# Recurrent layers ordered over three units, and decay arguments by one product with a block diagonal

**Profiler page.** How to read it: one execution, slowest core, us unless ns; L and a number is a source line. 1 busy time by engine, 2 the same in 40 slices (tenths; PEclk the granted TensorE clock), 3 DMA queues, 4 the chain that set the end, 5 groups by cost and what they waited for, 6 DMA issues and landing times. The chain is left out here.

```text
span 1010.9 us, 17671 instructions
## 1 busy us (share of the span) xinstructions
PE 795.7 (79%) x6019; PEld 511.1 (51%) x6093; DVE 689.5 (68%) x1779; ACT 462.3 (46%) x783; POOL 260.3 (26%) x234
## 2 busy tenths in 40 slices
PE   2577888777877788877897537999978989886697
PEld 2463555445554455544654334555544555555454
DVE  2768978777788877888787666555455665744554
ACT  2256465654666645665566111222325655552221
POOL 1323534432244223432334260000430202001000
PEclk7688999989999899899998757999969999996799
DMA  5500000000000000000000000000000000000001
GB/s 164 119 2 1 1 2 1 2 1 2 1 2 1 1 3 2 1 1 1 2 1 2 1 0 1 0 0 0 1 1 2 2 1 3 1 2 1 0 1 41
DMA packets 21773, 9.30 MB, mean 9 GB/s; under 512 B 13197, under 2 KB 20906, under 8 KB 21690
## 3 DMA queue, kind: packets, MB, share of 16 engines
q1 hardware_dynamic: 19178, 7.41, 2.9%
q10 hardware_dynamic: 2512, 0.79, 0.3%
HBM read 7.15 MB, written 1.05 MB: 8 GB/s over the span
## 5 line engine op out<-in xcount | busy, mean ns | idle before, releaser
L1064 DVE TENSOR_TENSOR eb<-eb,Gs 128x512 f32<-128x512 f32 x128 | 92.6, 725 | 44.7 <-ACT eb L827 23.1
L1922 DVE TENSOR_REDUCE mx<-bank 128x2 f32<-128x512 f32 x128 | 83.8, 687 | 56.6 <-PE bank L1782 56.6
L505 PE MATMUL bank<-hnT,wi 128*128 128x512 f32 x192 | 107.5, 659 | 10.4 <-DVE cv L1036 9.1
L1036 DVE SCALAR_TENSOR_TENSOR cv<-bank,pla,cv 128x510 f32<-128x510 f32 x144 | 107.0, 744 | 3.4
L611 PE MATMUL bank<-eb,dtx 128*32 128x128 f32 x1024 | 56.9, 296 | 60.6 <-DVE eb L1064 60.4
L827 ACT ACTIVATE eb<-bank 128x512 f32<-128x512 f32 x128 | 74.8, 599 | 57.3 <-PE bank L599 48.6
L1782 PE MATMUL bank<-km,q 32*128 32x256 f32 x512 | 77.6, 419 | 21.0 <-ACT Pt L1875 14.0
L1875 ACT ACTIVATE Pt<-bank 128x512 f32<-128x512 f32 x128 | 69.5, 595 | 52.8 <-PE bank L1796 52.7
L1408 ACT ACTIVATE f_sg<-bank 128x512 f32<-128x512 f32 x56 | 33.3, 598 | 130.0 <-PE bank L1330 129.9
L1483 DVE TENSOR_TENSOR f_it<-f_sg,bank 128x512 f32<-128x512 f32 x56 | 38.5, 687 | 74.1 <-PE bank L1330 59.6
L611 PEld LDWEIGHTS bank<-eb,dtx 128*32 128x32 f32 x1024 | 20.6, 110 | 133.3 <-DVE eb L1064 101.7
(11 more groups left out here) (241 smaller groups left out, 1684.2 us busy)
## 6 DMA issues: line engine op xcount, KB each, us to landing
wi_all<-in_W_in SPq DMA_DIRECT2D x1, 1164.0 KB, 10.8
x_tok<-in_x SPq DMA_DIRECT2D x4, 256.0 KB, 14.1
out_x<-x_tok SPq DMA_DIRECT2D x1, 1024.0 KB, 4.5
wo_all<-in_W_out SPq DMA_DIRECT2D x1, 512.0 KB, 9.2
moe_gate<-in_gate SPq DMA_DIRECT2D x1, 512.0 KB
moe_up<-in_up SPq DMA_DIRECT2D x1, 512.0 KB
moe_down<-in_down SPq DMA_DIRECT2D x1, 512.0 KB
wi_all<-in_W_in SPq DMA_DIRECT2D x1, 388.0 KB, 5.6
```

The lines of the kernel that those rows point to most:

```text
L505: pe.matmul(bk[:], wi[:, off:off + P], hnT[:], start=True, stop=True).then_inc(w, 1)
L1036: ins = V.scalar_tensor_tensor(acc[:, :, s:], src[:, :, :SEQ - s], pla[:, j:j + 1], acc[:, :, s:], ALU.mult, ALU.add)
L1064: V.tensor_tensor(eb[q][:], eb[q][:], Gs[p][:, c, None, :].to_broadcast([P, 4, CHUNK]), ALU.mult).then_inc(s_M, 1)
L1922: V.tensor_reduce(mx[s][:, :, col], PN[H % NB][:].rearrange("p (c t) -> p c t", c=2), AX.X, ALU.max).then_inc(n_r[H % NB], 1)
```

**Timings so far.**

| what | before |
|---|---|
| time, median of 3 | 1017.67 us |
| the profiled execution's time | 1012.57 us |
| its span | 1010.9 us |
| TensorE matmul busy | 795.7 us (79%) |
| VectorE busy | 689.5 us (68%) |
| ScalarE busy | 462.3 us (46%) |
| GpSimd busy | 260.3 us (26%) |
| decay products with `selh`, TensorE | 512 of 235 ns |
| convolution taps, VectorE | 144 of 744 ns |
| product with Gs, VectorE | 128 of 725 ns |

**Reference program.**

```python
# 4 layers, D_MODEL 128, D_INNER 256, 8 heads of 32, D_STATE 128, convolution of 4 taps
for l in range(N_LAYER):
    h = h + _mamba2_layer(_rmsnorm(h, block_norm_w[l]), W_in[l], ...)

def _mamba2_layer(h, Wi, cw, cb, dtb, Alog, Dh, gw, Wo):
    z, xBC, dt = jnp.split(h @ Wi, [D_INNER, D_INNER + CONV_DIM], axis=-1)
    xp = jnp.pad(xBC, ((0, 0), (D_CONV - 1, 0), (0, 0)))
    xBC = jax.nn.silu(cb + sum((xp[:, k:k + L, :] * cw[:, k] for k in range(D_CONV))))
    xs, Bm, Cm = jnp.split(xBC, [D_INNER, D_INNER + D_STATE], axis=-1)
    dt = jax.nn.softplus(dt + dtb)
    dA = jnp.exp(dt * -jnp.exp(Alog))
    # scan: hs = hs * dA_t + (dt_t * x_t) B_t ; y_t = hs . C_t
    y = ys + Dh * xs
    y = _rmsnorm(y * jax.nn.silu(z), gw)
    return y @ Wo
```

**Patch.** There are two parts. First, the decay arguments of a turn take two products in place of six. `cTs` has in its rows the three bfloat16 parts of the running sums, and now also rows of ones from row 32 on. The right side `cdiag` has `negsel` in its rows below 32, and in rows 32 to 55 a block diagonal over the heads, which eight DMAs per unit write from the transposed sums. Second, the loop over layers is written out, and each step works on the eight turns of unit n, on n+1 (projections 1 and 2, z, silu, transposes, G), on n+2 (transposed input, dt, softplus, running sums, projections 3 and 0) and on the end of n-1. `eb` has four buffers in place of two. The decay arguments run five turns ahead, in place of two. The layers' weights are scaled once, on GpSimd, in place of once a layer on VectorE. The loads of the weights of later stages are spread between the steps.

```diff
         def decay...
-            at(pe, pd_r[q], 5 - q, n, pd_turn(i) + FREE)
+            need(pe, pd_r[q], D // 2)
             bk = PDk[q]
             pe.matmul(bk[:], identb[:], maskneg[:].rearrange("p h t -> p (h t)"), start=True, stop=False)
-            for r in range(4):
-                pe.matmul(bk[:, r * P:(r + 1) * P], selh[:, 4 * q + r, :], cTs[p][:, cs],
-                          start=False, stop=False, skip_group_check=True)
-            ins = pe.matmul(bk[:], cTs[p][:, cs], negsel[:, 4 * q:4 * q + 4, :].rearrange("k h t -> k (h t)"),
+            if i == 0:
+                pe.wait_ge(s_diag[n % 2], 16 * HEADS * (n // 2 + 1))
+            ins = pe.matmul(bk[:], cTs[n % 2][0:ROWS, cs],
+                            cdiag[n % 2][:, c, 4 * q:4 * q + 4, :].rearrange("k h t -> k (h t)"),
                             start=False, stop=True)
             ins.then_inc(pd_w[q], 1)
...
+        def diagonal(m):
+            p = m % 2
+            sp.wait_ge(pm_r, TURN_M["cT", m] + 1)
...
+            for h in range(HEADS):
+                sp.dma_start(cdiag[p][ONE + h:ONE + PARTS * HEADS:HEADS, :, h, :],
+                             cTs[p][h:PARTS * HEADS:HEADS, :].rearrange("k (c t) -> k c t", c=UC)
+                             ).then_inc(s_diag[p], 16)
...
+        # TensorE
+        for n in range(-2, STEPS + 1):
+            a, b, c, d = there(n - 1), there(n), there(n + 1), there(n + 2)
             for i in range(8):
                 if i == 0:
+                    if b:
+                        S(n)
+                    if c:
+                        xproj(n + 1, 1)
+                elif i == 1:
+                    if c:
+                        xproj(n + 1, 2)
+                    if b:
+                        Einter(n)
+                elif i == 2:
+                    if c:
                         zproj(n + 1, 0)
+                    if b:
+                        inter(n)
+                elif i == 3:
+                    if c:
                         zproj(n + 1, 1)
+                    if a:
+                        sumsq(n - 1)
+                elif i == 4 and a:
+                    outp(n - 1)
+                elif i == 5 and c:
+                    xturn(n + 1, 0)
+                    xturn(n + 1, 1)
+                elif i == 6 and c:
+                    bturn(n + 1)
+                    G(n + 1)
+                elif i == 7 and d and n > -2:
+                    xproj(n + 2, 3)
+                    xproj(n + 2, 0)
+                if b:
+                    y(8 * n + i)
+                decay(8 * n + i + 5)
+                if i == 0 and d:
+                    hT(n + 2)
+                elif i == 1 and d:
+                    dt(n + 2)
...
+                elif i == 4 and d:
+                    cum(n + 2)
+                elif i == 6 and d:
+                    cTr(n + 2)
...
+        # ScalarE
+        for n in range(-2, STEPS + 1):
+            E(8 * n + 3)
+            Scopy(n)
+            E(8 * n + 4)
+            tap(n + 1, 1)
+            hnT_copy(n + 2)
+            Eint(n)
+            E(8 * n + 5)
+            tap(n + 1, 2)
+            expv(n + 2)
+            square(n - 1)
+            E(8 * n + 6)
+            silus(n + 1)
+            E(8 * n + 7)
+            E(8 * n + 8)
+            Btok_copy(n + 1)
+            E(8 * n + 9)
+            Gs_copy(n + 1)
+            expd(n + 2)
+            tap(n + 2, 3)
+            tap(n + 2, 0)
+            E(8 * n + 10)
...
+        # VectorE
+        for n in range(-2, STEPS + 1):
             for i in range(8):
+                if b:
+                    M(8 * n + i)
+                if i == 0 and a:
+                    gate(n - 1)
+                elif i == 1:
+                        taps(n + 1, 1)
+                elif i == 2:
+                        dt_bias_add(n + 2)
+                        taps(n + 1, 2)
+                elif i == 3:
+                        yinter(n)
+                        softplus(n + 2)
+                elif i == 4 and a:
+                    meansq(n - 1)
+                elif i == 5:
+                        residual(n - 1)
+                        split(n + 2)
+                elif i == 6:
+                        dtx_(n + 1)
+                        squares(n + 3)
+                elif i == 7:
+                        taps(n + 2, 0)
+                        cT_copy(n + 2)
+                        normal(n + 3)
```

More of the change, by code:

```diff
@@ L145, in mamba @@
     cT = [sb(f"cT{i}", [P, BATCH]) for i in range(2)]
[L146 to L151, removed]
+    wmods = sb("wmods", [P, 2 * 6 * P])
+    wmod = [wmods[:, i * 6 * P:(i + 1) * 6 * P].rearrange("p (j d) -> p j d", j=6) for i in range(2)]
     h_tok = sb("h_tok", [P, CHUNKS, DM])
@@ L168, in mamba @@
     va = [sb(f"va{i}", [P, UC * HEADS]) for i in range(8)]
-    dts = sb("dts", [P, UC, HEADS])
+    dts = [sb(f"dts{p}", [P, UC, HEADS]) for p in range(2)]
     av = sb("av", [P, UC * HEADS])
@@ L207, in mamba, with layer, rows_of, there @@
         sem(f"s_{n}") for n in "yt yo g gsq ssq ms2 rs2 fin finr".split())
[L209 to L219, removed]
+    dchS, dchG = sem("dchS"), sem("dchG")
+    def layer(m):
+        return m // UNITS
+    def rows_of(m):
+        return slice(m % UNITS * UC, (m % UNITS + 1) * UC)
+    def there(m):
+        return 0 <= m < STEPS
+    TURN_A, TURN_G, TURN_M = {}, {}, {}
+    def claim(table, kind, m):
+        if there(m):
+            table[kind, m] = len(table) + (2 if table is TURN_A else 0)
+    for n in range(-2, STEPS + 1):
+        claim(TURN_A, "x1", n + 1)
+        claim(TURN_A, "hT", n + 2)
+        claim(TURN_A, "x2", n + 1)
+        if n == -2:
+            claim(TURN_A, "x3", 0)
+            claim(TURN_A, "x0", 0)
+        for kind in ("z0", "z1", "xt0", "xt1", "bt"):
+            claim(TURN_A, kind, n + 1)
+        if n > -2:
+            claim(TURN_A, "x3", n + 2)
+            claim(TURN_A, "x0", n + 2)
+        for kind, m in (("S", n), ("E", n), ("inter", n), ("out", n - 1), ("G", n + 1)):
+            claim(TURN_G, kind, m)
+        for kind, m in (("dt", n + 2), ("ssq", n - 1), ("cum", n + 2), ("cT", n + 2)):
+            claim(TURN_M, kind, m)
+    def turn_a(kind, m):
+        t = TURN_A[kind, m]
+        return PA[t % 2], pa_w[t % 2], pa_r[t % 2], t // 2
     lnv = sb("lnv", [P, CHUNKS])
@@ L360, in A2, with taps @@
             ins.then_inc(s_dtxd, 1)
[L362 to L366, removed]
+        def taps(m):
+            _, _, free, t = turn_a("x3", m)
+            g.wait_ge(free, t + 1)
+            acc = cv[3][:].rearrange("p (b t) -> p b t", b=2)
             for s in (1, 2, 3):
-                t = prod[k][s - 1][:].rearrange("p (b t) -> p b t", b=2)
+                t = prod[s - 1][:].rearrange("p (b t) -> p b t", b=2)
@@ L369, in taps, with gate @@
                 ins = nc.gpsimd.tensor_tensor(acc[:, :, s:], acc[:, :, s:], t[:, :, :SEQ - s], ALU.add)
                 if s < 3:
-                    cG.link(ins)
+                    ch.link(ins)
                 else:
                     ins.then_inc(s_gt, 1)
[L375 to L384, removed]
+        def gate(n):
+            yt = yts[n % 2]
+            g.wait_ge(s_yt, n + 1)
@@ L396, in step @@
[L396 to L406, removed]
+            g.wait_ge(s_yo, n + 1)
+            for kind in ("z0", "z1"):
+                _, _, free, t = turn_a(kind, n)
+                g.wait_ge(free, t + 1)
+            nc.gpsimd.tensor_tensor(yt[:], yt[:], sz[n % 2][:], ALU.mult).then_inc(s_g, 1)
@@ L412, in finish, with weights @@
             nc.gpsimd.tensor_tensor(fr[:, own], fs[:, own], mhalf[:, 0:UC], ALU.pow).then_inc(s_finr, 1)
-        cG = Chain(g, dchG, 2 * len(GTAPS))
+        def weights():
+            g.wait_ge(s_ld, 32)
+            g.wait_ge(s_par, 1)
+            for l in range(1, LAYERS):
+                nc.gpsimd.tensor_scalar(wi_all[:, l, :], wi_all[:, l, :], par[:, l, PBN:PBN + 1], None, ALU.mult)
+            for l in range(LAYERS):
+                for q in range(2):
+                    ins = nc.gpsimd.tensor_scalar(wo_all[:, l, q, :], wo_all[:, l, q, :],
+                                                  par[:, l, PGW + q:PGW + q + 1], None, ALU.mult)
+            ins.then_inc(s_wb, 1)
         start_rstd(0, slice(0, UC))
         start_rstd(1, slice(UC, CHUNKS))
-        A(0)
+        root(0)
         masks()
[L419 to L433, removed]
+        for n in range(-2, STEPS + 1):
+            if there(n + 1):
+                taps(n + 1)
+            if there(n - 1):
+                gate(n - 1)
+                root2(n - 1)
+                if n - 1 >= STEPS - UNITS:
+                    finish(n - 1 - (STEPS - UNITS))
+            if there(n + 1):
+                decayed(n + 1)
+            if there(n + 3):
+                root(n + 3)
+            if n == -1:
+                weights()
+            if n == 0:
+                later_constants()
     @block.tensor
@@ L531, in cTr, with xturn, bturn @@
```

(146 more changed lines are left out.)

641 lines of the change are left out of this document (254 added, 387 removed).

**After the run.** New time over old: 1.0896, so slower.

The kernel became slower: 1108.61 us (median of 4 runs, 1107.82 to 1115.76) against 1018.63 us for the kernel before beside it. The ratio is 1.0896, 95% interval 1.0845 to 1.0946. The forecast was 1041 us with a range of 990 to 1068: the right side, at about a quarter of the size. One of the five executions of a later run, with the dt products moved, was in a slower state (1107.7 us at a granted clock of 0.81, the four others 1082.9 to 1088.0), and its profile is of that one, so only its time is used.

What follows compares the result with a forecast made beforehand. VectorE was the bound: 26.3 us of work plus 7.1 idle in two round trips, 33.4 at most, about 32.6 us a unit against 31.0. Sixteen units give +26 us, so 1041 us, range 990 to 1068.

Steps and rivals of the forecast that it cites:

- +26 us for the order: Recurrent stage: a unit takes about 32.6 us, 1.6 more than now; sixteen units give +26 us.
- 33.4 less 0.5: Recurrent stage: a unit of 33.4 us at most, less 0.5 for scaling gone and shorter port waits, given as about 32.6.
- The pipeline makes VectorE wait out two round trips: Recurrent unit: VectorE idles 2.4 us before the dt bias add and 4.7 us before the taps of group 0.
- TensorE's durations are those of the kernel before: Round trips on TensorE: a projection was taken at 1.02 us and the dt products at 1.05 us.
- Two products in place of six save 3 us of TensorE a unit: Eight decay turns: each loses four products of 128 columns, 0.39 us, about 3 us of TensorE per unit.
- DMA work is small and has time: Recurrent unit: the DMA work is small and has half a unit of time.
- None of VectorE's work gets shorter but for 0.5 us of scaling and port waits: VectorE in a unit: no large operation gets shorter; scaling gone and shorter port waits take off 0.5 us.
- Fill and drain are nearly nothing: Start and end of the sixteen units: filling and draining the pipeline adds nearly nothing.

**Why the prediction was right in its direction and wrong in its size.**

The main cause. Of the 95 us that the profiled execution grew, 65 lie in twelve units of the steady loop. About 42 of these are TensorE's granted clock, which fell to 0.50 (1.2 GHz) in every unit, for some 14 to 17 us of its 37.5, around two stretches of up to 2.6 us in which TensorE stood idle. With spare products in those idle stretches and nothing else changed, the clock over twelve units went from 0.80 to 0.97, twelve units from 450.4 to 408.6 us, and the kernel from 1108.6 to 1067.1 us. The block diagonal's product on 64 rows took part in it: widened to all 128 rows, the kernel took 1069.0 us at a clock of 0.89. These two gains are read as the same 40 us and not added, since both bring the clock up and come down to a unit of 34 us; no run has both. Another 23 us of the twelve units are put down to the new order, at a clock that hardly falls, and 33 us are the later first unit.

Against that the forecast had +26 us for the order, and nothing for either the clock or the first unit. So its error of some 70 us is two terms, the clock (42) and the first unit (33), less 3 us that the order cost under its forecast and 3 us that the last units gave back. That the order's own part came so near, 1.9 us a unit against the forecast's 1.6, is in part luck: its waits were larger than forecast and VectorE's work was smaller, as told below. The forecast's sum slips as well: 33.4 less 0.5 is 32.9 us a unit and not 32.6, so its own terms give +30 us.

Point by point:

- *The pipeline makes VectorE wait out two round trips: for the dt products, which stand on TensorE behind a projection that waits for VectorE's taps, and for the taps of group 0, which stand behind G, a projection and ScalarE's products.* Right, and the trips are the ones named. Forecast were idle times of 2.4 us for the dt products and 4.7 us for the taps of group 0. Measured with the clock kept up by the spare products: 2.8 and 3.9 us. A further 1.4 us ahead of the taps of group 1 was missed: ScalarE's accumulator stands behind an exponential that waits for the unit's first output product, and this one waits for VectorE's gate. Missed too were about 1.4 us for the output projection ahead of the residual, 0.4 us for the running sums and 0.8 us without a name: 10.7 us idle a unit in all, where the forecast had 7.1.
- *TensorE's durations are those of the kernel before.* This step failed, and it is the largest part of the error. It took 1.02 us for a projection and 1.05 us for the dt products, from a stretch with the clock at 1.00. After the change they took 2.08 and 1.87 us in this trip, as the clock was 0.50 from about 318 to 328 us of the trace, so that the wait was 5.5 us and not 2.4. The trips themselves make the idle stretches ahead of the fall: a wait of VectorE for TensorE has its counterpart, TensorE waiting for VectorE. The Trainium skill, in "TensorE: Matmul & The Clock Gate", Part 1, names a cold state of 1.2 GHz and a warm one of 2.4 GHz, set by how busy TensorE has recently been; the trace agrees as to the two levels, 0.50 and 1.00.
- *Two products in place of six save 3 us of TensorE a unit.* Wrong: the turn went from 0.66 to 0.64 us, about 0.2 us a unit. The forecast took the row's 0.39 us for four products as their price. It is the time from the first product's start to the last one's end; in a stream the next product starts 0.22 us after the first of the four. And the switch to 64 rows took the rest back: the second product starts 0.32 us after the first, and work behind it again 0.32 us later, against 0.23 and 0.21 us with 128 rows (a turn of 0.44 us).
- *DMA work is small and has time.* Right: with six products, the same kernel took 1069.4 us without the block diagonal's DMAs and 1067.8 us with them (then read by no product).
- *None of VectorE's work gets shorter but for 0.5 us of scaling and port waits.* Mis-sized: VectorE's work in a unit went from 25.8 to 23.5 us, which favours the change by 1.8 us more than forecast. The scaling gave 8.7 us in twelve units. More came from small operations on the running sums, which before ran under GpSimd's taps and no longer do: the two casts and the operation `va<-ct` took 32.4 us in twelve units before and 6.6 after. The squares of the next input went the other way, from 11.3 to 21.1 us, as they now run under GpSimd. This is the timeline before, and then after:

```profile
311.89 4.00 POOL L369 TENSOR_TENSOR cv<-cv,prod 128x510 f32<-128x510 f32 x3 [1.27 <-ACT cv L775]
...
312.64 0.88 DVE L1265 CAST cp<-ct 128x32 bf16<-128x32 f32 x1 [0.15 <-DVE ct L1016]
...
313.78 0.95 DVE L1267 CAST cp<-va 128x32 bf16<-128x32 f32 x1
```

```profile
300.12 0.18 DVE L1297 CAST cp<-ct 128x32 bf16<-128x32 f32 x1
...
300.56 0.18 DVE L1299 CAST cp<-va 128x32 bf16<-128x32 f32 x1
```

  The Trainium skill, in "SBUF — State Buffer", "SBUF: two separate sides", says that GpSimd and certain kinds of VectorE instruction share a pair of ports by an exclusive lock: whichever starts first holds it for its whole instruction, and the other stands still. The trace agrees for these casts: they end at 313.52 and 314.73 us, and GpSimd's first two instructions at 313.48 and 314.69; without GpSimd beside them they take 0.18 us. Waits of this kind took back part of the gain where the taps of group 0 were moved forward: that kernel took 1063.4 us, with VectorE's work up from 281.7 to 301.6 us in twelve units.
- *Fill and drain are nearly nothing.* This step failed too, by 33 us for the fill. The first unit's square (the square of its gated output) starts at 138.1 us, 33.3 later than before; the three units behind the steady ones give back 2.8. A unit is now worked on in more steps before it is done. VectorE's first product with Gs starts at 83.0 us against 67.4 (+15.6), and from there to the first square it is 55.1 us against 37.4 (+17.7). The first square came at 130.6 to 143.3 us in every run with the new order, at 134.9 with the spare products, so little of it is the clock. The causes are read from the traces; no run took them apart.

What stays open. Why the clock is lower with a product on 64 rows: the runs show that it is here, with order, DMAs and sums equal, and that four spare products on 128 rows beside it don't make up for it (1112.3 us). Whether the rows themselves do it, or the 0.2 us that they add to every turn, isn't shown, nor is how the 40 us divide between clock and turn. And the 23 us in twelve units that remain at a clock of 0.97: at 34.0 us a unit VectorE has 10.7 us without work against 6.4 before, and 9.9 of them are named waits; but with both trips shortened and TensorE's idle time filled a unit still took 34.0 us (the kernel 1052.4 us), since VectorE's work grew by as much as its waits shrank. So that the order costs these 23 us is read from the waits and not shown by a run that removes them. The four `eb` buffers and the loads of later weights, now spread between the steps, changed together with the order, and no run parts them from it.

**What to carry to other kernels.**

Before an order is rewritten so that work runs ahead, follow each buffer that is claimed again within a step from the engine that frees it, through the other engines, back to the first one: that trip is idle time for the busiest engine, however far ahead the rest runs. Then look at what the trip does to TensorE's idle stretches, for its products may take twice as long afterwards, and they lie in the very trip that is waited for. And take the price of a product in a stream from the starts of neighbouring rows, not from its own duration.

**What the runs showed of the hardware that was not expected.**

- The product on 64 rows costs time at both of its edges. The weight load of 64 rows stands behind the product before it (0.23 us without work on the load queue in the row below, kernel after), and so 512 columns of bf16 take 0.32 us from start to start, against 0.22 us between products that all have 128 rows.

```profile
304.33 0.09 PEld L674 LDWEIGHTS bank<-cdiag,cTs 64*128 64x128 bf16 x1 [0.23 <-issue]
```

- Adding work made the kernel faster three times: 27 spare products of 512 columns a unit (1108.6 to 1067.1 us), six products in place of two (to 1069.4 us), and 64 rows of zeros more in a product (to 1069.0 us). In each the granted clock over twelve units rose, from 0.80 to 0.97, 0.91 and 0.89. It isn't a rule: four spare products of 128 columns in every turn raised it to 0.84 and gained nothing (1112.3 us). The windows row of the run with six products, over twelve units:

```profile
137.52:554.13 416.61, 319.73 (x2521) 210.27 (x2520) 280.80 (x769) 223.14 (x373) 132.74 (x108) 0.91 0.02 5
```
